# The row gathers of a graph network as a loop over pairs of chunks, with their indices loaded per chunk

### What does this kernel compute?

```python
# layer 0
messages = x[src] * edge_probs[:, None] * weight
out = segment_sum(messages, dst)
# layer 1, two repeats
m = einsum('ei,eio->eo', hx[src], W_of_edge)        # W_of_edge: a small net of the edge's 13 features
agg = segment_sum(m, dst) * inv_deg[:, None]        # then a GRU cell
# layer 2, two attention layers (3 heads, then 1)
e = leaky_relu(alpha_s[src] + alpha_d[dst]); p = exp(e - segment_max(e, dst)[dst])
out = segment_sum(h[src] * (p / z[dst]), dst)
# layer 3, two relational layers, edge_type in 0..7
s = segment_sum(x[src] * (edge_type == r)[:, None], dst); out = out + (s / cnt) @ W[r]
```

### What was edited?

The Python loop that wrote out every gather of a pass becomes a hardware loop on GpSimd alone, whose body is the gathers of two chunks (an even and an odd one, 72 to 92 indirect DMAs); the loop's head is set at slot 0 through `head_slot`. The body must be the same in each round, so the indices come from two fixed tiles `ib[0]` and `ib[1]`. SyncE fills them, one DMA of 128 x 52 int32 for a chunk, out of `srci` or `typi`: the loads of chunks 0 and 1 at the start of a pass, that of chunk c + 2 after the keys of chunk c up to about 0.9 of it, and ahead of `put(k, c)`. It is SyncE that now waits for `d_gbfree`; GpSimd waits for the index tile's semaphore, and takes its 16 back with a nop. In pass 0 the four searches (`find`) of GpSimd stand between loops, and so behind the gathers of chunks 7, 11, 15 and 19 instead of 6, 10, 14 and 18.

```diff
--- before.py
+++ after.py
@@ -38,6 +38,8 @@
 NH = T // 8
 NQ = (NH + 1) // 2
 HOOK = {6 + 2 * i: i for i in range(8)}
+ONLY_POOL = (mybir.EngineType.Pool,)
+HEAD = {mybir.EngineType.Pool: 0}
 GROUPS = ((0, 4), (4, 4), (8, 4), (12, 2))
 
 
@@ -193,6 +195,7 @@
         fC = sb("fC", [P, 129])
         fM = sb("fM", [4, 129])
         x0 = sb("x0", [P, 24])
+        ib = [sb(f"ib{i}", [P, TC], I32) for i in range(2)]
 
         psA = [ctx.enter_context(nc.psum_tensor(f"psA{i}", [P, 512], F32)) for i in range(2)]
         psB = [ctx.enter_context(nc.psum_tensor(f"psB{i}", [P, 1024], F32)) for i in range(3)]
@@ -222,6 +225,7 @@
         l_key = [sem(f"l_key{i}") for i in range(2)]
         l_ew = [sem(f"l_ew{i}") for i in range(2)]
         l_xe = [sem(f"l_xe{i}") for i in range(2)]
+        l_idx = [sem(f"l_idx{i}") for i in range(2)]
         l_att = [sem(f"l_att{i}") for i in range(3)]
         l_out = [sem(f"l_out{i}") for i in range(2)]
         l_gat = [[sem(f"l_gat{k}_{i}") for i in range(2)] for k in range(7)]
@@ -366,10 +370,19 @@
                 n = min(1024, NH * 512 - q * 1024)
                 sp.dma_start(atts[q % 3][:, 0:n], attrT[:, q * 1024:q * 1024 + n]).then_inc(l_att[q % 3], 16)
 
+            def load_idx(k, c):
+                if c >= 2:
+                    sp.wait_ge(d_gbfree, NCH * k + c - 1)
+                sp.dma_start(ib[c % 2][:, :], (srci if k < 5 else typi)[:, span(c)]).then_inc(l_idx[c % 2], 16)
+
             def stream(k):
                 pk = PICK[k]
                 if k:
                     sp.wait_ge(d_nodes, k)
+                else:
+                    sp.wait_ge(l_src, 16)
+                for c in range(2):
+                    load_idx(k, c)
                 if k in (3, 4):
                     sp.wait_ge(l_spread, 16 * (NJ + 1) * (k - 2))
                 load_keys(pk, 0)
@@ -396,6 +409,8 @@
                     if k == 0 and c + 2 < NCH:
                         load_ew(c + 2)
                     done = keys_until(pk, done, pk.until(c, 0.9 * (fwidth[k] - 1) / fwidth[k]))
+                    if c + 2 < NCH:
+                        load_idx(k, c + 2)
                     put(k, c)
                     if k == 0 and HOOK.get(c + 2) == 7:
                         sp.wait_ge(d_cum, 1)
@@ -474,16 +489,26 @@
                     pool.indirect_dma_start(exti[:, j * width:(j + 1) * width], None, table,
                                             at(fndi[:, half * HALF + j:half * HALF + j + 1])).then_inc(l_rows, 16)
 
-            def gathers(k, table, idx, width):
-                for c in range(NCH):
-                    if c >= 2:
-                        pool.wait_ge(d_gbfree, NCH * k + c - 1)
-                    for i in range(TC - OFF[k]):
-                        o = (c % 2) * TC * 36 + i * width
-                        t = c * TC + i
-                        pool.indirect_dma_start(gb[:, o:o + width], None, table, at(idx[:, t:t + 1])).then_inc(l_gat[k][c % 2], 16)
-                    if k == 0 and c in HOOK:
+            def gathers(k, table, width, pairs):
+                with nc.Fori(0, pairs, engines=ONLY_POOL, head_slot=HEAD):
+                    for s in range(2):
+                        pool.wait_ge(l_idx[s], 16)
+                        pool.nop().then_inc(l_idx[s], -16)
+                        for i in range(TC - OFF[k]):
+                            o = s * TC * 36 + i * width
+                            pool.indirect_dma_start(gb[:, o:o + width], None, table, at(ib[s][:, i:i + 1])).then_inc(l_gat[k][s], 16)
+
+            def gather_pass(k, table, width):
+                if k:
+                    gathers(k, table, width, NCH // 2)
+                    return
+                begun = 0
+                for c in sorted(HOOK):
+                    if HOOK[c] % 2 == 0:
+                        gathers(k, table, width, c // 2 + 1 - begun)
+                        begun = c // 2 + 1
                         find(HOOK[c])
+                gathers(k, table, width, NCH // 2 - begun)
 
             def fix(k):
                 f = fwidth[k]
@@ -508,14 +533,13 @@
             pool.wait_ge(l_src, 16)
             pool.wait_ge(d_first, 1)
             saved = 0
-            for k, (table, idx, width) in enumerate(((x, srci, 16), (tab1a, srci, 16), (tab1b, srci, 16), (tab2a, srci, 20),
-                                                     (tab2b, srci, 36), (tab3a, typi, 32), (tab3b, typi, 16))):
+            for k, (table, width) in enumerate(((x, 16), (tab1a, 16), (tab1b, 16), (tab2a, 20), (tab2b, 36), (tab3a, 32), (tab3b, 16))):
                 if k:
                     pool.wait_ge(d_nodes, k)
                 if k in (3, 4):
                     pool.indirect_dma_start(x0[:, 0:12 if k == 3 else 1], None, xn2a if k == 3 else xn2b, at(firsti)
                                             ).then_inc(l_spread, 16)
-                gathers(k, table, idx, width)
+                gather_pass(k, table, width)
                 fix(k)
                 if k == 0:
                     pool.wait_ge(d_ends, 1)
```

### What did one profiled run look like?

The page is one execution under the profiler, slowest core; times in us unless marked ns, Lnnn a source line. Parts: engine busy times, 40 slices in busy tenths (PEclk is TensorE's granted clock), DMA queues, the critical chain, the costliest instruction groups (busy, mean ns, idle before and its releaser), DMA issues.

```text
span 38949.8 us, 326187 instructions
## 1 busy us (share of the span) xinstructions
PE 21926.8 (56%) x118044; PEld 13747.4 (35%) x118044; DVE 17213.7 (44%) x42682; ACT 1101.2 (3%) x2110; POOL 18769.7 (48%) x19078
## 2 busy tenths in 40 slices
PE   4455545656546555545555466665555555666665
PEld 3344433434334343333333222222444443322222
DVE  3334444444434444435555444444444444333333
ACT  0000000000000000000000000000000000000000
POOL 5444445444444444445655555555344443344444
PEclk7677767777767777767777677777677776677776
DMA  1000000000000000001111111111000000000000
GB/s 49 20 19 20 20 16 15 15 15 15 15 13 15 15 15 15 15 13 35 37 35 35 26 26 28 28 28 28 28 23 23 23 23 23 15 13 13 13 13 13
DMA packets 1085485, 827.41 MB, mean 21 GB/s; under 512 B 394267, under 2 KB 994789, under 8 KB 1075437
## 3 DMA queue, kind: packets, MB, share of 16 engines
q0 software_dynamic: 610368, 215.76, 5.0%
q1 hardware_dynamic: 471760, 589.41, 4.7%
q10 hardware_dynamic: 1757, 1.36, 0.0%
HBM read 440.45 MB, written 364.65 MB: 21 GB/s over the span
## 4 chain that ended last, share of the span: by engine, by line
PE 41%; issue 37%; DVE 15%; another core or an unknown queue 3%; DVEq 2%; POOL 0%; DMA 0%; ACT 0%; ACTq 0%; POOLq 0%; SPq 0%
PE psB L654 29%; PE psB L713 7%; DVE Sb L1072 4%; DVE arena L971 3%; PE psA L704 2%; DVE xT L990 2%; DVE prod L1107 1%; DVE gb L998 1%; PE psB L776 1%; PE psA L686 1%; DVE gb L1039 1%; PE psA L687 0%; DVEq L989 0%; DVE arena L1036 0%
## 5 line engine op out<-in xcount | busy, mean ns | idle before, releaser
L654 PE MATMUL psB<-xp,arena 128*128 128x224 bf16 x54684 | 6986.8, 280 | 6954.4 <-issue 6229.1
L654 PEld LDWEIGHTS psB<-xp,arena 128*128 128x128 bf16 x54684 | 5502.3, 104 | 8519.2 <-issue 7719.4
L654 PE MATMUL psB<-ext,arena 128*128 128x280 bf16 (+1 forms) x28644 | 5511.0, 345 | 3761.7 <-issue 3079.8
L990 DVE TENSOR_TENSOR xT<-psB,hm 128x448 f32<-128x448 f32 (+4 forms) x2666 | 1833.8, 688 | 7906.2 <-remote 6772.5
L713 PE MATMUL psB<-w2as,hid 128*128 128x256 f32 x12896 | 3850.4, 430 | 2575.4 <-issue 2444.1
L654 PEld LDWEIGHTS psB<-ext,arena 128*128 128x128 bf16 x28644 | 2936.3, 104 | 6335.9 <-issue 3992.9
L1107 DVE TENSOR_TENSOR prod<-psB,gb 128x1024 f32<-128x1024 f32 x1612 | 1974.0, 1225 | 5693.5 <-remote 4616.7
L654 PE MATMUL psB<-arena,ext 128*128 128x448 bf16 x13020 | 3118.8, 384 | 2114.6 <-issue 2107.1
L484 POOL DMA_INDIRECT gb<-tab1b,srci x2852 | 2765.4, 970 | 3006.5 <-DVE prod L1112 2061.0
L484 POOL DMA_INDIRECT gb<-tab1a,srci x2852 | 2764.7, 969 | 2933.9 <-DVE prod L1112 2049.2
L713 PEld LDWEIGHTS psB<-w2as,hid 128*128 128x128 f32 x12896 | 2634.4, 212 | 3937.1 <-issue 3638.6
(11 more groups left out here) (310 smaller groups left out, 12465.9 us busy)
## 6 DMA issues: line engine op xcount, KB each, us to landing
arena<-key_d SPq DMA_DIRECT2D x1984, 64.0 KB
S2a<-Sb SPq DMA_DIRECT2D x62, 1404.0 KB
S2b<-Sb SPq DMA_DIRECT2D x62, 884.0 KB
S3a<-Sb SPq DMA_DIRECT2D x62, 832.0 KB
gb<-tab1a,srci POOLq DMA_INDIRECT x2852
gb<-tab1b,srci POOLq DMA_INDIRECT x2852
ext<-in_attrT SPq DMA_DIRECT2D x402, 104.0 KB
gb<-tab2b,srci POOLq DMA_INDIRECT x2604
```

What stands on the lines that cost most here:

```text
L654: m = pe.matmul(psB[b][:, u * 512:u * 512 + W], pk.onehot(n)[:, g, u * P:(u + 1) * P], pk.part(g, i), start=g == 0 and i == 0, stop=g == N ...
L990: v.tensor_tensor(chosen(pk)[:, us], psB[b][:, :].rearrange("p (u w) -> p u w", u=2)[:, us, 0:JB * pk.F].rearrange("p u (j f) -> p u j f", ...
```

### How long did it take before?

| | before |
|---|---|
| median of 3 runs | 38959.59 us (38936.86 to 39032.59) |
| the profiled execution's own time | 38951.11 us |
| its span in the trace | 38949.8 us |
| TensorE matmul busy | 21926.8 us (56%) x118044 |
| TensorE weight load busy | 13747.4 us (35%) x118044 |
| VectorE busy | 17213.7 us (44%) x42682 |
| GpSimd busy | 18769.7 us (48%) x19078 |
| mean granted clock of TensorE | 0.721 |
| chain that ended last | PE 41%, issue 37%, VectorE 15% |

### What was expected?

The gathers were taken to bound the kernel by starving TensorE. From 38960 us, 363 given back at chunk boundaries and 75 added for pass starts and later searches made 38670 us, range 37900 to 39250.

### What happened to the run time?

New time over old: 1.0428, so slower.

The changed kernel takes 40645.69 us (median of 8 runs, 40592.39 to 40674.96) against 38960.08 us before: ratio 1.0428, 95% interval 1.0416 to 1.0439. It is 4.3% slower, 1,685 us, where 38,670 us was forecast.

What follows compares the result with a forecast made beforehand.

Steps and rivals of the forecast that it cites:

- the starving would stay: TensorE under gathers: still starved, the cause being the gathers' own work or traffic; all gathers stay at 961 ns each.
- the loop's jump: GpSimd between chunks: the loop's jump and waits are hidden, as GpSimd is idle 31 us there.
- a later start: Passes 0, 3, 4, 5, 6: gathers begin with SyncE's index load near 0.9 of the chunk before; 363 us given back.
- 363 us: Chunk boundaries of passes 0, 3, 4, 5, 6 fall under gathers: 1.17 us given back each, over 62 chunks in five passes.
- The link: Passes 1 and 2: only the index load's landing moves, 2.2 us for a larger one, with TensorE at full pace.
- The starts of passes: Starts of passes, together with the later searches: cost perhaps 75 us.
- The counter-case: New link exposed in every chunk: 434 loads at 2.2 us make 955 us, thus 39915 us; slower had chance 0.26.
- The other rival: GpSimd's instruction stream starves TensorE, so a loop would free it and save thousands of microseconds; chance one in ten.

### Why was the prediction wrong?

**What it had right.** It said that the gathers bound this kernel by starving TensorE, that the starving would stay since it doesn't come from where GpSimd's instructions come from, and that the loop's jump would be hidden in GpSimd's idle time. All three held as far as the runs can tell: with breaks put into the gathers of two passes the kernel took 36,436 us instead of 38,848, with the loop alone taken back it kept its slowness (1.0411 times the kernel before, against 1.0428), and in the changed kernel, which has the loop, TensorE ran 21 matmuls in the last 36 us of a burst of pass 3. The Trainium skill says in Runtime: NRT & Kernel Launch, section Instruction fetch mechanics, that a taken branch out of the pages at hand makes the engine wait for a fetch. No trace here shows such a wait; if there is one, it falls into the 35 us or so that GpSimd is idle between bursts, and it doesn't show in the time.

**The step that failed: a later start was taken to be free, or a gain.** The forecast took a chunk to last as long as its gathers plus the rest, so that the place of a burst within the chunk only decided which work it covered, and it gave back 363 us in passes 0, 3, 4, 5 and 6 for a chunk boundary that would now be covered. That was read from one chunk of pass 0. In that pass and its like the sum was right in kind: passes 0 and 5 gained 50 and 85 us (pass 6 lost 23), though their index loads went out 69 to 81 us behind the product that frees the buffer, most of a chunk; with the load put at that product the gain of passes 0 and 5 was gone. In passes 3 and 4 it was wrong in sign and by far, +1,371 us instead of -145. Their gathers had not started at the chunk's boundary, but in its middle, at the product that frees the buffer, and SyncE's new load stands behind 0.88 of the chunk's keys: the first gather came 22.5 us after that product in pass 3 and 17.1 in pass 4 (medians), where it had come 0.3 us after it. This later start is the main cause of the outcome: put alone into the kernel before, by a wait, it cost 1,113 us in these two passes, and taken out of the changed kernel, by an earlier load, it gave 1,092 back (1,163 and 1,045 when kernels on one chip are compared). So it isn't the delay by itself that costs, but which part of the chunk's work the burst then covers.

**Why the start matters so much.** A burst of gathers doesn't starve TensorE from its beginning. In the kernel before it ran 73 matmuls in 12.5 us of a burst in pass 0 before it fell away to at most 5 in 5 us, but 158 in 30.4 us in pass 3 (medians over the chunks). Pass 3 starts its burst ahead of VectorE's scans, and under runs of them some gathers take longer. In the kernel before, the timelines of VectorE and then of GpSimd in one such stretch:

```profile
19015.21 4.98 DVE L1072 TENSOR_TENSOR_SCAN Sb<-sub,Sb,prod 128x52 f32<-128x52 f32 x21
...
19023.79 4.93 DVE L1072 TENSOR_TENSOR_SCAN Sb<-sub,Sb,prod 128x52 f32<-128x52 f32 x21
```

```profile
19016.65 2.09 POOL L484 DMA_INDIRECT gb<-tab2a,srci  x1 [0.30 <-issue]
...
19025.74 3.87 POOL L484 DMA_INDIRECT gb<-tab2a,srci  x1 [0.30 <-issue]
```

Two gathers took 2.09 and 3.87 us instead of 0.95, each begun under a run of 21 scans. Of the 2,480 gathers of pass 3, 131 took over 1.5 us; in the changed kernel 8 did. Such a break is not a loss: with three rests of 3.9 us added to each burst of passes 0 and 6, the matmuls within a burst rose from 88 to 292 and from 95 to 240, the chunks went from 81.9 to 66.5 and from 88.7 to 64.4 us, and the kernel from 38,848 to 36,436 us. After a rest TensorE runs at full pace again under the next gathers. So the change most likely lost twice in passes 3 and 4: bursts that start behind most of the scans have fewer breaks (a gather of pass 3 went from 1,080 to 958 ns, 4.9 us less in a burst of 40), so TensorE starves after 13.2 us and 66 matmuls; and the scans themselves, bound by VectorE, moved between the bursts, where they count. How the loss splits between the two wasn't tried, and no run gives pass 3 its early start without these breaks. The Trainium skill says in SBUF — State Buffer, section SBUF: two separate sides, that the descriptors of a DMA issued by GpSimd are generated on GpSimd's own cores, and that these can't write them while a VectorE operation in a two-port mode holds the port pair that the two engines share. The held-up gathers above (2.09 and 3.87 us) look like such a wait, but no run here shows that the scans hold that pair; that the breaks were a help is what the runs add.

**The link was taken to be free.** In passes 1 and 2 the forecast let nothing move but the load's landing, 2.2 us during which TensorE would work at full pace. From the load's issue to the first gather 2.5 us passed, and the first gather came 4.9 us after the last product instead of 2.7, so the size was right; but it wasn't free: these passes lost 368 us, 3.0 us a chunk (368 over 2 x 61). TensorE isn't at full pace there, while VectorE is taken up: in the 5 us ahead of one burst of the changed kernel TensorE was busy for 2.92 and VectorE for 4.67. The matmuls in a burst fell from 118 to 105 and the time between bursts grew from 33.6 to 36.6 us. With the start delayed further, to the end of the sums, they fell to 88 and a chunk took 5 us more than before the change. With passes 3 and 4 relieved of the late start, the same link still cost them 2.2 and 2.4 us a chunk. So the index loads of passes 1 to 4 make about 650 us of the outcome (368 + 279), and the late start about 1,090; passes 0, 5 and 6 give 112 back. No run separates the link in passes 1 and 2 from SyncE's new wait for the free buffer, which stands ahead of its stores and later keys. The starts of passes, for which the forecast had put 75 us together with the later searches, cost nothing that shows: outside the seven stretches of gathers the changed kernel's profiled execution was 33 us shorter.

**The counter-case was too small.** The strongest way to a slower kernel was named as the link exposed in every chunk, 955 us and thus 39,915 us. The link indeed cost about its own length in four of seven passes, and next to nothing in passes 5 and 6. What was missed is that the new link has an issuer with an order of its own, and that in two passes its place in this order, not its latency, sets the start.

**The other rival fell too.** That GpSimd's stream of instructions starves TensorE, and a loop would free it, had a chance of one in ten: with the loop in place TensorE starves as with the same instructions written out (21 matmuls in 36 us with the loop; with and without it the kernels lose in the same passes, within 26 us of each other in each).

What stays open is what in a burst starves TensorE, be it the writing of descriptors or the traffic of 128 small rows per gather, and where TensorE's instructions wait. The fetches of 16 KB pages on the instruction queue that carries 949 of them, one for about every 249 matmuls and weight loads of TensorE, took 0.9 to 2.3 us each before the change and 0.9 to 2.2 after it. In the chunk of pass 0 of the kernel before that begins its burst at 3,016 us, none of them was under way from 3,021.5 to 3,072.5 us, the whole starved part, so a slow page fetch isn't what TensorE waits for there.

### What carries over to other kernels?

When a wait moves from the engine that used it to an engine with a queue of its own, look up for each pass what stands ahead of it in that queue: a start that used to hang on an event now hangs on everything ahead of it, and one chunk of one pass doesn't tell for the others. Don't take a stretch in which one engine slows another for dead time by its length; look at when in it the slowing begins, and at what work lies in the part before that. If a long burst of one engine's small DMAs starves another, try it in pieces: a longer burst with breaks made the chunks of two passes 19 and 27% shorter.

### What did the hardware show that had not been expected?

- Under gathers of 128 rows every 1.25 us TensorE keeps its pace for 70 to 100 matmuls where no gather is held up (passes 0, 1, 2, 5 and 6 of the kernel before), and then falls to 2 to 4 in 5 us at a granted clock of 0.50, until some microseconds after the last gather. A rest of 4.2 us more than usual brought full pace back (29 matmuls in 5 us at clock 1.00) while gathers ran.
- With three rests in a burst of 42 gathers, GpSimd itself became the bound of pass 6: 0.3 us are left between bursts.
- Under runs of 21 f32 scans on VectorE a gather's issue on GpSimd took 2.09 and 3.87 us instead of 0.95.
- From the issue of a small load by SyncE (128 x 52 int32, SBUF to SBUF) to the start of the GpSimd gather that waits for it, 2.5 us passed in passes 1 and 2 (median), and 3.4 us in the other passes of the changed kernel, where the load went out shortly ahead of the store of the sums (4.7 in one chunk of pass 3).
